# A state-space mixer's preparation: another form of log1p, convolution taps moved between waits, one subtraction moved to GpSimd

## The diff under test

Three edits in the preparation. With e = exp(-|x|) and u = 1 + e, log1p(e) was ln(u) * e / (u - 1), with e itself where u is 1; now it is ln(u) - ((u - 1) - e), the term in brackets being the rounding error of 1 + e. The twelve taps of B and C, one block of DVE before, now stand in three rounds of four: ahead of the copy of the running sums, ahead of the low halves, and between these and the negated ones. ScalarE copies the turned high halves before its exponential of the chunk decay, where it did so after. The subtraction that makes CSJ goes from DVE to GpSimd, ahead of GpSimd's subtraction for XL. Beside that, several semaphores are merged into counters with the same waits.

```diff
 (DVE)
-            step(dve.tensor_scalar(pDA, pA, -1.0, 1e-30, ALU.add, ALU.max))
-            step(dve.reciprocal(pDA, pDA))
-            step(dve.tensor_tensor(pDA, pDA, pC, ALU.mult))
-            step(dve.scalar_tensor_tensor(pC, pA, 1.0, pC, ALU.is_equal, ALU.mult))
+            step(dve.scalar_tensor_tensor(pDA, pA, 1.0, pC, ALU.subtract, ALU.subtract))
             dve.wait_ge(sem("prep_scalar"), 2)
-            step(dve.tensor_tensor(pDA, pDA, pCS, ALU.mult))
-            step(dve.tensor_tensor(pDA, pDA, pC, ALU.add))
+            step(dve.tensor_tensor(pDA, pCS, pDA, ALU.subtract))
             step(dve.tensor_tensor(flat(DT), pDA, pB, ALU.add))
...
-            dve.wait_ge(sem("cs_ready"), 1)
-            vs.step(dve.tensor_copy(pCS, ps[:, 5, :]))
-            vs.wait(dve)
+            def tap(s):
                 for i in range(4):
                     w = CVP[:, CT + i // 2, TAPS - 1 - s:TAPS - s]
+                    if s == 1:
+                        dve.wait_ge(sem("bc_tap"), i + 1)
                     ins = dve.scalar_tensor_tensor(pCV[:, i, s:SEQ], ps[:, 1 + i, 0:SEQ - s], w, pCV[:, i, s:SEQ],
                                                    ALU.mult, ALU.add)
...
+            tap(1)
+            dve.wait_ge(sem("prep_tensor"), CUMULATED)
+            step(dve.tensor_copy(pCS, ps[:, 5, :]))
             dve.sem_inc(sem("cs_kept"), 1)
-            dve.wait_ge(sem("prep_scalar"), 3)
-            dve.tensor_tensor(flat(CSJ), pCS, pC, ALU.subtract).then_inc(sem("csj_made"), 1)
             dve.tensor_tensor(pA, ps[:, 6, :], pCS, ALU.subtract).then_inc(sem("dec_arg"), 1)
+            tap(2)
             (low halves, CSL)
+            vs.wait(dve)
+            tap(3)
             (low halves of the negated, CJL)
-            (the twelve taps, after a wait for all four of ScalarE's products)
 (ACT)
+            act.wait_ge(sem("prep_tensor"), TURNED)
+            for n, bank in enumerate((0, 7)):
+                act.activation(CSH[...], ps[0:SH, bank, :], ACT.Copy).then_inc(sem("cs_hi"), 1)
             act.wait_ge(sem("dec_arg"), 1)
             act.activation(CD.rearrange("p t h -> p (t h)"), ps[:, 6, :], ACT.Exp).then_inc(sem("cd_ready"), 1)
-            (the same wait and copies to CSH)
 (POOL)
             pool.drain().then_inc(sem("dm_made"), 1)
+            pool.wait_ge(sem("cs_kept"), 1)
+            pool.wait_ge(sem("prep_scalar"), 3)
+            pool.tensor_tensor(CSJ.rearrange("p t h -> p (t h)"), pCS, pC, ALU.subtract).then_inc(sem("csj_made"), 1)
             pool.wait_ge(sem("m_xh"), 2)
             (XL, two subtractions, as before)
```

More of the change, by code:

```diff
@@ L277, in macaron @@
         vs = Chain(sem("vector_step"))
+        gs = Chain(sem("pool_step"))
         bar = sem("stage_barrier")
@@ L374, in ffn_pool @@
             if layer == 1:
-                pool.memset(SQA, 0.0).then_inc(sem("sqa_zero"), 1)
-                pool.wait_ge(sem("sqa_zero"), 1 if stage == 3 else 2)
+                gs.step(pool.memset(SQA, 0.0))
+                gs.wait(pool)
             for down in (False, True):
@@ L792, in att_pool @@
             pool.memset(SSZ, 0.0)
-            pool.drain().then_inc(sem("a_step"), 1)
-            pool.wait_ge(sem("a_step"), 1)
+            gs.step(pool.drain())
+            gs.wait(pool)
             pool.affine_select(out=MKT, in_=MKT, compare_op=ALU.is_ge, fill=0.0, base=0,
@@ L798, in att_pool @@
                                pattern=[[-OCT * NKV, 2], [-NKV, OCT]], channel_multiplier=1)
-            pool.drain().then_inc(sem("a_step"), 1)
-            pool.wait_ge(sem("a_step"), 2)
+            gs.step(pool.drain())
+            gs.wait(pool)
             pool.affine_select(out=MKT, in_=MKT, compare_op=ALU.is_ge, fill=0.0, base=HD - 1,
@@ L804, in att_pool @@
                                pattern=[[OCT * NKV, 2], [NKV, OCT]], channel_multiplier=-1)
-            pool.drain().then_inc(sem("a_step"), 1)
-            pool.wait_ge(sem("a_step"), 3)
+            gs.step(pool.drain())
+            gs.wait(pool)
             pool.tensor_tensor(MVT, MVH[:, 0, :], MVH[:, 1, :], ALU.add)
@@ L1199, in mix_sync @@
             turns(sp, step, lambda b: None)
+        STEPS, WIDE, CUMULATED, TURNED, TURNED_J, INNER_DONE, OUTER_DONE = range(1, 8)
         def mix_prep_vector(dve):
@@ L1210, in step @@
                 vs.wait(dve)
-            dve.wait_ge(sem("dtp_ready"), 1)
+            dve.wait_ge(sem("prep_tensor"), STEPS)
             step(dve.tensor_tensor(th(pA), th(ps[:, 0, :]), wide(DTB), ALU.add))
@@ L1230, in mix_prep_vector @@
             dve.tensor_scalar(pB, flat(DT), DT_MIN, None, ALU.max).then_inc(sem("prep_vector"), 1)
-            dve.wait_ge(sem("cs_ready"), 1)
-            vs.step(dve.tensor_copy(pCS, ps[:, 5, :]))
-            vs.wait(dve)
-            dve.sem_inc(sem("cs_kept"), 1)
-            dve.wait_ge(sem("prep_scalar"), 3)
-            dve.tensor_tensor(flat(CSJ), pCS, pC, ALU.subtract).then_inc(sem("csj_made"), 1)
[L1238 to L1252, removed]
+            def tap(s):
                 for i in range(4):
                     w = CVP[:, CT + i // 2, TAPS - 1 - s:TAPS - s]
+                    if s == 1:
+                        dve.wait_ge(sem("bc_tap"), i + 1)
                     ins = dve.scalar_tensor_tensor(pCV[:, i, s:SEQ], ps[:, 1 + i, 0:SEQ - s], w, pCV[:, i, s:SEQ],
@@ L1260, in mix_prep_vector @@
                         ins.then_inc(sem("bc_conv"), 1)
-                if s < 3:
-                    vs.wait(dve)
+            tap(1)
+            dve.wait_ge(sem("prep_tensor"), CUMULATED)
+            step(dve.tensor_copy(pCS, ps[:, 5, :]))
+            dve.sem_inc(sem("cs_kept"), 1)
+            dve.tensor_tensor(pA, ps[:, 6, :], pCS, ALU.subtract).then_inc(sem("dec_arg"), 1)
+            tap(2)
+            for n, bank in enumerate((0, 7)):
+                dve.wait_ge(sem("cs_hi"), n + 1)
+                half = slice(n * SEQ, (n + 1) * SEQ)
+                dve.tensor_tensor(CSL[:, half], ps[0:SH, bank, :], CSH[:, half].bitcast(fp32),
+                                  ALU.subtract).then_inc(sem("cs_lo"), 1)
+            vs.wait(dve)
+            tap(3)
+            for n, bank in enumerate((5, 6)):
+                dve.wait_ge(sem("cj_hi"), n + 1)
+                half = slice(n * SEQ, (n + 1) * SEQ)
+                dve.scalar_tensor_tensor(CJL[:, half], ps[0:SH, bank, :], -1.0, CJH[:, half].bitcast(fp32),
+                                         ALU.mult, ALU.subtract).then_inc(sem("cj_lo"), 1)
             dve.wait_ge(sem("dec_ready"), 1)
@@ L1268, in mix_prep_vector @@
             step(dve.tensor_tensor(D6[:, :, 5:6, :], D6[:, :, 3:4, :], cd[:, :, 2:3, :], ALU.mult))
-            dve.wait_ge(sem("g_ready"), 1)
+            dve.wait_ge(sem("prep_tensor"), INNER_DONE)
             dve.tensor_tensor(GM.rearrange("p (a c) i -> p a c i", a=2),
@@ L1286, in mix_prep_scalar @@
             act.wait_ge(sem("mp_loaded"), 16 * 7)
-            act.wait_ge(sem("bc_ready"), 1)
+            act.wait_ge(sem("prep_tensor"), WIDE)
             for i in range(4):
@@ L1293, in mix_prep_scalar @@
             act.activation(pC, pB, ACT.Ln).then_inc(sem("prep_scalar"), 1)
+            act.wait_ge(sem("prep_tensor"), TURNED)
+            for n, bank in enumerate((0, 7)):
+                act.activation(CSH[:, n * SEQ:(n + 1) * SEQ], ps[0:SH, bank, :], ACT.Copy).then_inc(sem("cs_hi"), 1)
             act.wait_ge(sem("dec_arg"), 1)
             act.activation(CD.rearrange("p t h -> p (t h)"), ps[:, 6, :], ACT.Exp).then_inc(sem("cd_ready"), 1)
-            act.wait_ge(sem("cst_turned"), 1)
-            for n, bank in enumerate((0, 7)):
-                act.activation(CSH[:, n * SEQ:(n + 1) * SEQ], ps[0:SH, bank, :], ACT.Copy).then_inc(sem("cs_hi"), 1)
             act.activation(DEC.rearrange("p t h -> p (t h)"), pA, ACT.Exp).then_inc(sem("dec_ready"), 1)
@@ L1302, in mix_prep_scalar @@
             act.activation(pCST[0:SH, SEQ:TOK], ps[0:SH, 7, :], ACT.Copy).then_inc(sem("cst_ready"), 1)
-            act.wait_ge(sem("csj_turned"), 1)
+            act.wait_ge(sem("prep_tensor"), TURNED_J)
             for n, bank in enumerate((5, 6)):
@@ L1310, in mix_prep_scalar @@
                 act.activation(dst, pCV[:, i, :], ACT.Silu).then_inc(sem("bc_done"), 1)
-            act.wait_ge(sem("go_ready"), 1)
+            act.wait_ge(sem("prep_tensor"), OUTER_DONE)
             blocks = GO.rearrange("p b n i -> p (b n i)")
@@ L1323, in mix_prep_tensor @@
                                    start=(k == 0), stop=(k == DK - 1))
-            mm.then_inc(sem("dtp_ready"), 1)
+            mm.then_inc(sem("prep_tensor"), 1)
             for i in range(4):
@@ L1329, in mix_prep_tensor @@
                                    XF[:, k, n * SEQ:(n + 1) * SEQ], start=(k == 0), stop=(k == DK - 1))
-            mm.then_inc(sem("bc_ready"), 1)
+            mm.then_inc(sem("prep_tensor"), 1)
             pe.wait_ge(sem("prep_vector"), 3)
```

(34 more changed lines are left out.)

## The program it belongs to

```python
zxbcdt = hidden_states @ W_in
dt = zxbcdt[..., D_INNER + CONV_DIM:]                  # 64 heads
xbc = _causal_conv1d(xbc, conv_w, conv_b)              # 4 taps, then silu; B and C are 128 columns each
dt = jax.nn.softplus(dt + dt_bias)
# in _ssd, per chunk of 128 tokens
dA = dt * A.reshape(g, hh)
dA_cs = jnp.cumsum(dA, axis=2)
L = jnp.exp(jnp.where(mask, diff, -jnp.inf))           # diff: dA_cs[i] - dA_cs[j]
Y = jnp.einsum('bcign,bcjgn,bcijgh,bcjghp->bcighp', Cm, Bm, L, dtx)
decay = jnp.exp(dA_cs[:, :, -1:] - dA_cs)
chunk_decay = jnp.exp(dA_cs[:, :, -1])
```

## The kernel as it stood

| | us |
|---|---|
| median of 3 runs | 970.28 (966.87 to 973.20) |
| the profiled execution, its own time | 970.95 |
| its span in the profile | 969.2 |
| PE busy | 827.3 (85%) |
| DVE busy | 792.4 (82%) |
| ACT (ScalarE) busy | 621.2 (64%) |
| POOL (GpSimd) busy | 225.6 (23%) |

### One profiled run, no edit

One profiled execution on the slowest core, in us unless ns is written; L12 is line 12 of the kernel. 1 busy time (PEld: TensorE's weight loads), 2 busy tenths in 40 slices (PEclk: granted clock), 3 DMA queues, 4 the chain that ended last, 5 costly groups with the idle time before them and its releaser, 6 DMA issues. The chain is left out here.

```text
span 969.2 us, 18314 instructions
## 1 busy us (share of the span) xinstructions
PE 827.3 (85%) x5355; PEld 685.0 (71%) x5360; DVE 792.4 (82%) x1364; ACT 621.2 (64%) x1058; POOL 225.6 (23%) x227
## 2 busy tenths in 40 slices
PE   4855687876977379999999999999999999999695
PEld 3743476665864167888888888878888888887584
DVE  4997954797556749999999999999999999997754
ACT  2533641543633567878878787877878788885363
POOL 2341001233755001111111111121111111112374
PEclk9987857997986699999999999999999999999798
DMA  6002551000001222222222222322222222210001
GB/s 211 1 0 71 78 82 66 0 1 1 0 0 44 56 67 75 92 73 86 79 86 72 78 89 78 93 70 86 73 81 86 74 87 77 85 61 34 1 0 43
DMA packets 72131, 59.05 MB, mean 61 GB/s; under 512 B 37600, under 2 KB 53728, under 8 KB 71968
## 3 DMA queue, kind: packets, MB, share of 16 engines
q1 hardware_dynamic: 70732, 57.08, 19.8%
q10 hardware_dynamic: 1364, 1.53, 0.6%
HBM read 54.13 MB, written 4.46 MB: 60 GB/s over the span
## 5 line engine op out<-in xcount | busy, mean ns | idle before, releaser
L1638 POOL TENSOR_TENSOR arena<-arena 128x512 f32<-128x512 f32 x64 | 83.5, 1305 | 458.6 <-ACT arena L1544 458.6
L1679 DVE SCALAR_TENSOR_TENSOR arena<-ps,arena 128x511 f32<-128x511 f32 (+2 forms) x192 | 143.7, 749 | 18.5 <-ACT arena L1503 3.0
L1427 PE MATMUL ps<-arena 128*128 128x256 f32 x512 | 127.5, 391 | 5.5 <-DVE arena L1729 5.5
L1370 PE MATMUL ps<-XH,HH 128*128 128x512 f32 x256 | 113.0, 441 | 3.0 <-DVE HL L1653 3.0
L1698 DVE TENSOR_TENSOR arena<-arena 128x384 f32<-128x384 f32 (+2 forms) x192 | 104.8, 602 | 12.4 <-ACT arena L1539 12.4
L1427 PEld LDWEIGHTS ps<-arena 128*128 128x128 f32 x512 | 91.6, 188 | 28.7 <-DVE arena L1729 12.8
L1509 ACT ACTIVATE arena<-ps 128x512 f32<-128x512 f32 x128 | 76.1, 595 | 52.5 <-PE ps L1391 52.5
L426 PE MATMUL ps<-XH,ring 128*128 128x512 f32 x224 | 92.8, 414 | 16.4 <-DVE arena L520 13.3
L1370 PE MATMUL ps<-XL,HH 128*128 128x512 f32 x256 | 100.6, 393 | 0.0
L1370 PE MATMUL ps<-XH,HL 128*128 128x512 f32 x256 | 100.5, 392 | 0.0
L1408 PE MATMUL ps<-arena 128*128 128x128 f32 x768 | 96.0, 275 | 1.4 <-DVE arena L1708 1.4
(11 more groups left out here) (221 smaller groups left out, 1814.8 us busy)
## 6 DMA issues: line engine op xcount, KB each, us to landing
arena<-in_w_zx SPq DMA_DIRECT2D x64, 256.0 KB, 2.8
arena<-cs_rows SPq DMA_DIRECT2D x64, 256.0 KB
arena<-in_w_out SPq DMA_DIRECT2D x64, 128.0 KB, 10.3
W<-in_w SPq DMA_DIRECT2D x1, 2304.0 KB, 10.5
arena<-in_w_gu SPq DMA_DIRECT2D x1, 1536.0 KB, 15.5
feature_rows<-arena SPq DMA_DIRECT2D x8, 192.0 KB, 2.6
arena<-feature_rows SPq DMA_DIRECT2D x24, 64.0 KB, 3.0
X<-in_x SPq DMA_DIRECT2D x1, 1024.0 KB, 6.0
```

The source lines that it names most:

```text
L1370: mm = pe.matmul(ps[:, bank, :], w[:, par, k, col:col + P], x[:, k, front * SEQ:(front + 1) * SEQ], start=(n == 1), stop=(n == 3 * DK))
L1427: mm = pe.matmul(ps[:, BO0 + c // 2, (c % 2) * DIM:(c % 2 + 1) * DIM], YG[:, u % 2, c * P:(c + 1) * P], WOS[:, u % 2, :], start=False, sto ...
L1638: pool.tensor_tensor(YA[:, back, :], YA[:, back, :], YQ[:, u % 2, :], ALU.add).then_inc(sem("m_ya"), 1)
L1679: dve.scalar_tensor_tensor(CV[:, u, s:SEQ], ps[:, BX, 0:SEQ - s], CVP[:, ds(t.tile(front, u), 1), TAPS - 1 - s:TAPS - s].squeeze(1), CV[:, ...
```

## Forecast, written ahead of the run

The preparation was taken as a serial chain whose saving reaches the end nearly whole, ScalarE holding the Silus: 970.3 - 7.2 = 963.1 us. Predicted 963.2 us, 8 times in 10 between 959.5 and 968.5.

## On the chip

The edit saved 0.76% of the run time.

The changed kernel takes 962.72 us (median of 6 runs, 960.87 to 965.07) against 970.04 us for the kernel before in runs beside it (6 runs, 966.87 to 973.20). The ratio is 0.9924, 95% interval 0.9896 to 0.9953: 7.3 us less, with an interval of about 4.6 to 10.1 us. Executions of one kernel differ by several us, so the traces say more of where the time went than the medians do.

What follows compares the result with a forecast made beforehand.

Steps and rivals of the forecast that it cites:

- Log1p: TensorE and not DVE sets the start of the sums: Chunk sums in the preparation: start limited by PE's B and C projections at 314.39; 4.2 us come off, not 5.6.
- The copy of the sums, held by the first round of taps: DVE's copy of the sums: possible at about 317.4, put at 318.0 behind the first taps; 3.7 us earlier than 321.68.
- The taps taken out of their block: DVE's twelve taps, 8.21 us in one piece, split into three fours; last tap at about 326.3 instead of 337.4.
- The hold by ScalarE: Silus wait for ScalarE's turned-row copies (to 326.9), table load and 2.60 us of Silu: 330.8; B and C matmul 7.2 us earlier.
- All behind it moves along: Everything behind the matmul of B and C shifts by the same 7.2 us.
- The loop takes only its start from the preparation: Mixer's loop, PE at 532.64 of 556.60 us: the preparation's saving should reach the end nearly whole.
- The forecast's way to the other side: Strongest way to not faster: loop engines reorder, 0.15 us in each of 64 turns gives back 9.6 us, for 973 us.
- The subtraction on GpSimd: The subtraction on GpSimd in the preparation ends before it is wanted; no time put on it.

## Looking back

### Why the prediction came out as it did

The prediction was 963.2 us, by a gain of about 7.2 us; measured were 962.72 us and 7.3 us. That the two agree to 0.5 us is in part luck: the gain's interval runs from 4.6 to 10.1 us, and inside the sum some terms missed to one side and some to the other.

Times "after the first copy" are counted from ScalarE's first copy of the turned layer norm, where the preparation begins. The kernel before was profiled twice. The first profile, from which the forecast was made, and the changed kernel's have the same TensorE clock in the projections of dt (5.25 and 5.24 us). In the second profile of the kernel before they took 7.06 us.

**The main cause.** The preparation is a serial chain ahead of a loop that keeps TensorE busy, and the change shortened it: from 50.02 us (first profile of the kernel before) or 48.39 us (second) to 40.80 us. Two parts did it. The new order, with the taps out of their block, brought the product of B and C 3.9 us forward, and the cheaper log1p about 2 us more. This is read at one clock, that of the second profile: 39.76 us after the first copy before, 35.85 us with the new order and the old quotient, and 33.86 us, an estimate, with both (32.41 us were measured, and 1.45 us more is what the slower projections delayed the sums in another kernel). How much of it a single pair of profiles shows depends on the clock: 8.29 us up to this product in the first pair.

**The 2.4 us between 5.9 and 8.29.** DVE's maximum in softplus took 2.04 us in the first profile of the kernel before, where it stood beside GpSimd's work for XL, and 0.43 us in the second: 1.61 us. The change takes this off the path too. In the changed kernel with the CSJ subtraction back on DVE the maximum took 2.04 us again, and the product of B and C still came after 32.40 us. Another 1.03 us are the sums, which ran at a lower clock in that profile, and 0.11 us lie behind them; nothing ties these to the change. The slower projections of dt, at last, delay the kernel before by 1.81 us and the changed one by 1.45 us, which takes 0.36 us off.

**Log1p: TensorE and not DVE sets the start of the sums.** Right. The prediction held that of 5.6 us of removed DVE steps only 4.2 would count, because TensorE's B and C projections end only then. In the changed kernel DVE was ready 1.9 us before these ended (312.09 and 314.01), and the sums followed without a wait. The net of the removed steps was 5.2 us and not 5.6 (six steps of 6.5 us went, two of 1.4 us came). With the old quotient put back in the changed kernel, the sums' copy came 1.87 us later and the product of B and C 1.62 us, or 1.99 us by the estimate at the slower clock; the median rose by 1.9 us. With the new log1p alone in the old order, DVE was 4.48 us faster and the product of B and C came 2.4 us earlier (334.42 to 331.99, from equal starts).

**The copy of the sums, held by the first round of taps.** Right in time, wrong in its parts. The forecast was 3.7 us earlier, and it went from 24.29 to 20.59 us after the first copy. The end of the taps was reckoned well. But the sums were to be ready only 0.6 us before that. They ended at 315.73 (314.71 + 1.02) and the copy began at 317.60, so the taps held it 1.9 us. At one clock the new order delays this copy, from 23.46 us (second profile of the kernel before) to 24.28 us (old quotient in the new order).

**The taps taken out of their block.** This is the larger part, and the prediction had its mechanism right: behind the copy the way to the product of B and C went from 16.30 to 11.57 us in the same two kernels, so the 0.8 us lost at the copy came back with 3.9 us to spare. The measured 3.9 us are the whole new order: the three rounds of taps, the CSJ subtraction on GpSimd, and the exchange on ScalarE (its copies of the turned rows ahead of the exponential of the chunk decay). No run separates the exchange from the taps.

**The hold by ScalarE: mis-sized.** The prediction had ScalarE copy the turned rows until 326.9 and then take 2.60 us of Silu, so that the product of B and C came at about 330.9, 33.5 us after the first copy; it came after 32.41. Four Silus that wait for no tap take 2.19 us, not 2.60, since the old duration held waits for DVE: the length of a grouped row was taken as work where part of it was waiting. The copies ended 0.66 us earlier than reckoned (325.86, at 28.85 and not 29.51 us after the first copy). In the same chain TensorE turned the sums into rows in 1.31 us, where the forecast's profile had 1.92:

```profile
322.48 1.92 PE L1337 MATMUL ps<-ident,arena 128*64 128x128 f32 x8 [0.84 <-DVEq L1234]
```

This was no gift of the change. The second profile of the kernel before turned them in 1.07 us, behind a pause of 3.01 us ahead of the sums.

**The exchange on ScalarE has a price that the prediction did not weigh.** From the start of the sums' copy to the end of ScalarE's last high halves it took 6.73 and 6.62 us in the two profiles of the kernel before, and 8.26 us in the changed kernel. There the table load ahead of the exponential (1.28 us from 320.83) lies between ScalarE's copies and the exponential, and TensorE waits 3.16 us for that exponential before it turns the next rows. In the kernel before the same load ran while ScalarE waited for its input. What the new order would gain with the exponential left ahead of the copies is open; up to about 1.3 us, the load's length, is an estimate from these rows.

**"All behind it moves along": missed in the first pair.** From the product of B and C to the loop's first split weights it took 9.32 us before and 8.39 after, as TensorE's clock there was 0.74 and not 0.63. The shift was 8.29 + 0.93 = 9.22 us, 2 us more than the forecast. But the second profile of the kernel before took 8.63 us for this stretch, so most of the 0.93 us is the execution and not the change.

**The loop takes only its start from the preparation: right, though the first pair of profiles seems to deny it.** That pair shows 2.23 us more in the loop, at a clock of 0.56 in its first 7.7 us where the kernel before had 1.00. But the second profile of the unchanged kernel shows 0.58 there and a loop of 553.97 us, against 553.95 us in the changed one. So the loss also occurs without the change. In the first pair the total looked right by an extra gain of 2 us and an extra loss of 2.2 us that nearly cancelled, which is luck. With the second profile the gain in the preparation is 7.6 us and the loops are equal; that this comes near the 7.3 us of the medians is luck as well, since 1.45 us of it are the slower projections of dt on one side alone. The forecast's way to the other side, 0.15 us in each turn, did not occur: from the split of weights in its third turn on, the loop took 535.0 to 535.1 us with and without the change.

**The subtraction on GpSimd** was said to end before it is wanted. True, and with the new log1p it was also not needed: with it back on DVE the product of B and C came 32.40 us after the first copy, against 32.41.

What stays open: why the clock falls in the first turn of some executions. With matmuls of zeros ahead of the loop it was 1.00 in the first turn and 0.79 in the second, in one profile each of two kernels; but an unfilled profile had 1.00 behind the same pause of 3.0 us, so the pause alone does not decide it. The Trainium skill, in "TensorE: Matmul & The Clock Gate", section "What's actually happening", says that the gate's observation runs free of the kernel, so the place of a change moves from one execution to the next. The two profiles of one unchanged kernel agree with that, with clocks of 1.00 and 0.58 in the same stretch, but the chip of the first is not on record, so that the two chips differ is not ruled out as the cause.

### What to carry to other kernels

In a serial stretch that spans all engines, price a removed step by what it was waited for: here 4.48 us of DVE work became 3.17 us at the next matmul, 2.4 us at the product behind, and about 2 us once other work stood in the same gap. Work that needs only early inputs belongs into the waits of its engine, as long as it is not put in front of what others wait for; the first round of taps held the sums' copy by 1.9 us, and the new order was still cheaper than the old block. And before a difference of a few us between two profiles is laid on a change, profile the unchanged kernel a second time.

### What the runs showed of the hardware

- DVE's maximum of a 128x512 f32 tile in SBUF against a constant took 0.43 us with GpSimd idle and 2.04 us beside GpSimd's two-input subtraction; it ended 0.28 us after that one. The Trainium skill, in "SBUF — State Buffer", section "Who interferes with whom", says that such a DVE instruction can claim a port pair that it shares with GpSimd, and that whoever comes second is blocked entirely; the trace agrees to about 0.15 us, since a start at the subtraction's end would have put the end 0.43 us behind it. DVE's taps, one input in PSUM and one in SBUF, took 0.68 us each with GpSimd at XL beside them (2.70 us for four), and as much without.
- TensorE's granted clock moved the same projections of dt (32 matmul records) between 4.81 and 7.06 us, and the loop's first turns by 2.2 us. Of the 7.06 us against 5.24, 1.45 us were left at the end of the projections of B and C behind them.
- ScalarE started its table load (1.28 us) while it still waited for the input of the function behind it, before the Silus of the old order for one. Its cost shows only where the input is there already, as before the exponential of the chunk decay in the changed kernel (load at 320.83, directly behind the copies).
